# Low halves of batch 2's squared hidden rows on GpSimd instead of VectorE, with new orders of steps

**Profile.** The page is one execution under the profiler, slowest core; times in us unless marked ns, Lnnn a source line. Parts: engine busy times, 40 slices in busy tenths (PEclk is TensorE's granted clock), DMA queues, the critical chain, the costliest instruction groups (busy, mean ns, idle before and its releaser), DMA issues.

```text
span 286.9 us, 5727 instructions; the slowest of 8 cores (285.8 to 286.9 us)
## 1 busy us (share of the span) xinstructions
PE 251.2 (88%) x1996; PEld 187.0 (65%) x1996; DVE 240.6 (84%) x645; ACT 216.3 (75%) x358; POOL 89.9 (31%) x251
## 2 busy tenths in 40 slices
PE   0982963767999899999998999999999999999993
PEld 0561622654556688675667886667888767788882
DVE  2489989968998999799499989998998994778684
ACT  2247668968699979779988785769898879877671
POOL 6000957216774153155501104432111025120000
PEclk9998699597999999999999999999999999999999
DMA  6999967000000300000030000100000100000101
GB/s 139 318 297 322 308 151 90 4 0 1 2 0 8 31 2 2 0 2 1 2 37 2 1 2 0 39 2 0 1 1 2 39 0 2 2 1 2 39 1 37
DMA packets 22478, 13.59 MB, mean 47 GB/s; under 512 B 17777, under 2 KB 21297, under 8 KB 21938
## 3 DMA queue, kind: packets, MB, share of 16 engines
q1 hardware_dynamic: 22450, 13.23, 18.1%
HBM read 12.18 MB, written 1.05 MB: 46 GB/s over the span
## 4 chain that ended last, share of the span: by engine, by line
DVE 39%; PE 32%; ACT 15%; issue 8%; POOL 3%; DMA 1%; POOLq 0%; DVEq 0%; ACTq 0%
PE ps L1288 7%; PE ps L1271 6%; DVE q_pad L1997 5%; PE ps L1095 4%; DVE hid L1944 3%; DVE prod_sb L878 3%; DVE x_all L2122 3%; ACT probs L1356 2%; PE ps L1294 2%; ACT q_t L1356 2%; DVE st L1949 2%; PE ps L1045 2%; PE ps L1063 2%; DVE raw_kv L878 1%; PE ps L1199 1%
## 5 line engine op out<-in xcount | busy, mean ns | idle before, releaser
L1641 POOL TENSOR_SCALAR_AFFINE_SELECT probs<-probs 128x256 f32<-128x256 f32 (+1 forms) x48 | 24.7, 529 | 34.8 <-ACT probs L1356 33.5
L1294 PE MATMUL ps<-moe_sb,relu_sb 128*128 128x256 f32 x144 | 34.0, 384 | 0.1
L2122 DVE SCALAR_TENSOR_TENSOR x_all<-ps,gate,x_all 128x256 f32<-128x256 f32 x64 | 27.9, 478 | 5.8 <-PE ps L1294 3.6
L1997 DVE TENSOR_REDUCE q_pad<-ps 128x2 f16<-128x512 f32 (+1 forms) x48 | 29.6, 691 | 0.0
L1294 PEld LDWEIGHTS ps<-moe_sb,relu_sb 128*128 128x128 f32 x144 | 26.6, 190 | 4.4 <-issue 1.0
L1271 PE MATMUL ps<-y_hi,moe_sb 128*128 128x256 f16 x192 | 28.9, 273 | 0.0
L1356 ACT ACTIVATE probs<-ps 128x512 f32<-128x512 f32 x48 | 25.0, 598 | 0.3
L1512 ACT ACTIVATE relu_sb<-relu_sb 128x512 f32<-128x512 f32 x36 | 22.7, 630 | 1.1
L1271 PEld LDWEIGHTS ps<-y_hi,moe_sb 128*128 128x128 f16 x192 | 18.1, 98 | 3.2 <-issue 0.8
L1288 PE MATMUL ps<-moe_sb,h_hi 128*128 128x256 f16 x128 | 19.3, 273 | 0.9 <-DVE h_lo L2102 0.9
L1356 ACT ACTIVATE q_t<-ps 128x1024 f16<-128x1024 f16 x16 | 16.0, 1018 | 4.0 <-PE ps L1086 4.0
(11 more groups left out here) (240 smaller groups left out, 657.9 us busy)
## 6 DMA issues: line engine op xcount, KB each, us to landing
moe_sb<-in_moe_t SPq DMA_DIRECT2D x2, 2304.0 KB, 19.9
probs<-in_w_t SPq DMA_DIRECT2D x2, 1024.0 KB, 9.4
x_all<-in_x SPq DMA_DIRECT2D x4, 256.0 KB, 11.9
ctx_all<-in_ctx_in SPq DMA_DIRECT2D x4, 256.0 KB, 7.1
v_all<-in_ctx_in SPq DMA_DIRECT2D x8, 128.0 KB, 5.6
out_x<-x_all SPq DMA_DIRECT2D x4, 256.0 KB, 2.2
wkv_sb<-in_wkv_t SPq DMA_DIRECT2D x1, 512.0 KB, 7.5
b_sb<-in_b SPq DMA_DIRECT2D x1, 512.0 KB, 8.3
```

Source lines behind the costliest of these rows:

```text
L1294: last = mm(down_ps[:, t * 256:(t + 1) * 256], relu_sb[:, g % HIDDEN_BUFFERS, m, t * 128:(t + 1) * 128], moe2_sb[:, m, at:at + 256], start ...
L1641: g.affine_select(out=diagonal, in_=diagonal, compare_op=ALU.is_ge, fill=0.0, base=0, pattern=[[0, len(heads)], [1, 128]], channel_multipl ...
L1997: drained(Bb, v.tensor_reduce(o, Bb.bank(it, ("row_max", n))[:, :].rearrange("p (h k) -> p h k", k=w), AX.X, ALU.max, negate=True))
L2122: last = v.scalar_tensor_tensor(sums, down_ps[:, n * 256:(n + 1) * 256], w, sums, ALU.mult, ALU.add)
```

**Starting point.**

| | before |
|---|---|
| median of three runs | 289.32 us (288.95 to 289.37) |
| the profiled execution | 288.67 us |
| its span, slowest of 8 cores | 286.9 us (cores 285.8 to 286.9) |
| busy: TensorE (PE) | 251.2 us, 88% |
| busy: VectorE (DVE) | 240.6 us, 84% |
| busy: ScalarE (ACT) | 216.3 us, 75% |
| busy: GpSimd (POOL) | 89.9 us, 31% |

**Task.**

```python
# x and ctx: 32 sequences of 256 tokens x 256 channels; four residual steps
x = x + tanh(g_xattn[0]) * spectral_attention(layernorm(x), ctx)    # FFTs, quaternion products
x = x + tanh(g_ffn[0])   * bit_ffn(layernorm(x))                    # ternary weights, 256 -> 1024 -> 256
x = x + tanh(g_xattn[1]) * causal_attention(layernorm(x), ctx, ctx) # 16 heads of 16
x = x + tanh(g_ffn[1])   * moe(layernorm(x))

def moe(x):          # 8 experts, the best 2 of each token count, and a shared ninth (cfc, cproj)
    logits = x @ gate_w.T
    _, idx = top_k(logits + lb_bias, 2)
    w = sigmoid(logits at idx);  w = w / (sum(w) + 1e-6)
    hidden = square(relu(einsum('nd,ehd->neh', x, w1)))
    expert_out = einsum('neh,edh->ned', hidden, w2)
    shared = square(relu(x @ cfc.T)) @ cproj.T
    return sum over the chosen experts of w * expert_out, + shared
```

**Modification.** GpSimd gets nine steps, e2 low0 to low8: it makes the low halves of batch 2's experts, and signals them with a semaphore of its own, s_h_lo_pool. VectorE keeps those of batch 3. TensorE's down products and ScalarE's reuse of the hidden buffers wait on the one or the other. The four lists of steps are written anew; no step leaves a list but VectorE's e2 low0 to low8, and the filler matmuls (two in each spin step) get a third step, spin2. Here are the early part and the end of TensorE's list, the end of VectorE's, the end of GpSimd's, and the code.

```diff
@@ -83,23 +83,23 @@
 
 
 ORDER_PE = """
-w1 spin0
-a0 ctx
-w1 spin1
-a0 proj_kv
-p0 ident
-a0 keys dft proj_q nyquist
+w1 spin0 spin1
+a0 ctx proj_kv keys dft proj_q nyquist
 p0 wsum
 a1 ctx
 h0 inverse
 a1 proj_kv
 f0 int1_T ffn1_0 ffn1_1
-a1 keys dft
+a1 keys
+w1 spin2
+a1 dft
 f0 int2_T ffn2
 a1 proj_q nyquist
-b0 query_T0 mask0 mask1 query_T1 max0 max1 mask2 mask3 max2 max3
+b0 query_T0 query_T1 mask0
+p0 ident
+b0 mask1 max0 max1 mask2 mask3 max2 max3
 a2 ctx
-b0 shift0 mask4 mask5 max4 exp0 max5
+b0 shift0 mask4 max4 mask5 exp0 max5
 a2 proj_kv
 b0 exp1 exp2 shift1
 h1 inverse
...
-e1 up7 up8
+e1 down5 down6
 b2 logits
+e1 up8
 f3 int2_T ffn2
 e2 up0 up1
 e1 down7 down8
-b3 mask0 mask1 query_T0 query_T1
+e2 down0
+b3 query_T0
 e2 up2
-b3 max0 max1
-e2 down0 up3
-b3 mask2 max2
-e2 down1
-b3 mask3 max3 shift0 mask4 max4 mask5 exp0 max5 exp1
+b3 mask0 query_T1 mask1 mask2 max0 max1 max2
+e2 up3 down1
+b3 mask3 max3 shift0 mask4 mask5 max4 exp0 max5 exp1
 e2 up4
 b3 exp2 shift1
 e2 down2 down3
 b3 exp3 mix0 exp4 exp5
 e2 up5 up6
-b3 mix1
-e2 up7
-b3 heads
-e2 down4 down5 up8 down6
+b3 mix1 heads
+e2 up7 down4 down5 up8 down6
 b3 moe
 e2 down7
 b3 logits
 e3 up0 up1 up2
 e2 down8
-e3 down0 up3 down1 up4 down2 up5 up6 down3 down4 up7 down5 up8 down6 down7 down8
+e3 down0 up3 up4 down1 down2 up5 up6 down3 up7 down4 down5 up8 down6 down7 down8
 """
 ORDER_ACT = """
...
 e0 down8
-b2 max3 max4 max5
-e1 rank down0
+h3 ham1
+b2 max0 max1 max2 max3
+p0 wlo4
+b2 max4 max5
 h3 ham2
-p0 wlo4
-h3 ham3 spectrum
-p0 vlo0
+e1 down0
+h3 ham3
+e1 rank
+h3 spectrum
+p0 wlo5
 e1 gates down1
-p0 wlo5
+p0 wlo6
 h3 x1
-f3 centre
+f3 centre int1
 e1 down2
-f3 int1
-p0 wlo6
 b2 heads
 f3 ffn1_0
 p0 wlo7
 e1 down3
+b2 y
 f3 amax0 ffn1_1
+p0 wlo8
 e1 down4
-p0 vlo1
-b2 y
-p0 wlo8
 f3 amax1
+p0 vlo0
 e1 down5
 f3 int2
+b2 logits low
+e2 rank
+p0 vlo1
 e1 down6
-b2 logits
-p0 vlo2
-e2 rank
-b2 low
 f3 ffn2
 b3 qstats
 e2 gates
 b3 qpad
 e1 down7 down8
-e2 low0 low1
-b3 max0 max1
-p0 vlo3
 e2 down0
-b3 max2
+p0 vlo2
+b3 max0 max1 max2
 e2 down1
 b3 max3 max4 max5
-e2 low2 low3 down2
-p0 vlo4
-e2 down3
-p0 vlo5
-e2 low4 low5
-p0 vlo6
+p0 vlo3
+e2 down2 down3
+p0 vlo4 vlo5 vlo6
 b3 heads
-e2 low6
 p0 vlo7
 b3 y
-e2 low7
+e2 down4
 b3 low
+e2 down5 down6 down7
 p0 vlo8
-e2 down4
+e3 low0
+e2 down8
+e3 down0
 b3 logits
-e2 down5 down6 low8
-e3 low0
-e2 down7
-e3 rank low1 low2
-e2 down8
-e3 low3 down0 low4 gates down1 down2 low5 down3 low6 down4 low7 down5 down6 low8 down7 down8
+e3 low1 low2 rank low3 gates down1 down2 low4 low5 down3 down4 low6 down5 low7 down6 low8 down7 down8
 """
 ORDER_POOL = """
 a0 stats nyquist
...
@@ -531,7 +516,14 @@
 f3 centre
 b2 y
 f3 int2_cols
-b3 qpad exp0 exp1 exp2 exp3 exp4 exp5 y
+b3 qpad
+e2 low0 low1 low2 low3
+b3 exp0 exp1 exp2
+e2 low4
+b3 exp3 exp4 exp5
+e2 low5
+b3 y
+e2 low6 low7 low8
 """
...
@@ -1275,7 +1268,10 @@
                     if u < FIRST_16:
                         pe.wait_ge(s_sq, g + 1)
                     else:
-                        pe.wait_ge(s_h_lo, g - ROUND * FIRST_16 + 1)
+                        if u == FIRST_16:
+                            pe.wait_ge(s_h_lo_pool, k + 1)
+                        else:
+                            pe.wait_ge(s_h_lo, g - ROUND * (FIRST_16 + 1) + 1)
                         if u == FIRST_16:
                             pe.wait_ge(s_v_lo, k + 1)
                     wait_free("e", u, ("down", k))
@@ -1497,7 +1493,11 @@
                     if g - HIDDEN_BUFFERS < ROUND * FIRST_16:
                         act.wait_ge(s_down, g - HIDDEN_BUFFERS + 1)
                     else:
-                        act.wait_ge(s_h_lo, g - HIDDEN_BUFFERS - ROUND * FIRST_16 + 1)
+                        old = g - HIDDEN_BUFFERS - ROUND * FIRST_16
+                        if old < ROUND:
+                            act.wait_ge(s_h_lo_pool, old + 1)
+                        else:
+                            act.wait_ge(s_h_lo, old - ROUND + 1)
                 act.wait_ge(s_up, g + 1)
                 hidden = relu_sb[:, g % HIDDEN_BUFFERS].rearrange("p m n -> p (m n)")
                 back = 1.0 if first(u) else moe_back[:, k:k + 1] if u < FIRST_16 else RELU_MAX / (16.0 * W_UP * Y_UP)
@@ -1654,8 +1654,15 @@
                     pw(RSTD, VE, 0).then_inc(s_cols_b, 1)
                     counts["pool_b_seen"] = link_b.k
 
-            def expert(it, kind, k):
-                pass
+            def expert(u, kind, k):
+                if kind != "low":
+                    return
+                g_ = u * ROUND + k
+                hidden, part = relu_sb[:, g_ % HIDDEN_BUFFERS], g_ % 2
+                pool.wait_ge(s_sq, g_ + 1)
+                if k >= 2:
+                    pool.wait_ge(s_down, g_ - 1)
+                g.tensor_tensor(h_lo[:, part], hidden, h_hi[:, part], ALU.subtract).then_inc(s_h_lo_pool, 1)
 
             def prepare(name):
                 if name == "norms":
@@ -2095,7 +2102,7 @@
                     rank_experts(u)
                 if kind == "gates":
                     gates(u)
-                if kind == "low" and u >= FIRST_16:
+                if kind == "low" and u > FIRST_16:
                     part = u * ROUND + k - ROUND * FIRST_16
                     hidden = relu_sb[:, (u * ROUND + k) % HIDDEN_BUFFERS].rearrange("p m n -> p (m n)")
                     dve.wait_ge(s_sq, u * ROUND + k + 1)
```

More of the change, by code:

```diff
@@ L113 @@
 a2 nyquist
-b0 moe
 a3 ctx
-b0 logits
-e0 up0 up1 up2 down0
+b0 moe logits
+e0 up0 up1 up2 down0 up3
 f1 int2_T
-e0 up3
+e0 down1
 f1 ffn2
-e0 up4 down1 down2
+e0 down2 up4
+p0 norms
 h2 inverse
[L123 to L130, removed]
+b1 query_T0 query_T1 mask0 mask1 mask2 max0 max1 max2
+e0 up5 up6 down3
+b1 mask3 max3 shift0
 f2 int1_T
-b1 exp0 mask5 max5 exp1 exp2
+b1 mask4 max4 exp0 mask5 max5 exp1 exp2
 f2 ffn1_0
@@ L136 @@
 b1 exp3 mix0 exp4 exp5
+e0 down5 down6
+b1 mix1
 f2 ffn1_1
-e0 down5
-b1 mix1
-e0 down6
 b1 heads
@@ L150 @@
 e0 down7
-b2 query_T0 query_T1
-e1 up1 up2
-b2 mask0 mask1 mask2 max0 max1 max2
+e1 up1
+e0 down8
+b2 query_T0 query_T1 mask0 mask1 mask2 max0 max1
+e1 up2
+b2 mask3
 a3 nyquist
+b2 max2 max3
 e1 up3
-e0 down8
-b2 mask3 max3 shift0 mask4 mask5 max4 exp0 max5 exp1
+b2 shift0 mask4 mask5 max4 exp0 max5
 e1 down0
-b2 exp2 shift1
-e1 down1
+b2 exp1 exp2 shift1
+e1 up4 down1
 b2 exp3 mix0 exp4
-e1 up4
 h3 inverse
@@ L173 @@
 f3 ffn1_1
-e1 down4 down5 down6
+e1 up7 down4
 b2 moe
-e1 up7 up8
+e1 down5 down6
 b2 logits
+e1 up8
 f3 int2_T ffn2
@@ L201 @@
 e2 down8
-e3 down0 up3 down1 up4 down2 up5 up6 down3 down4 up7 down5 up8 down6 down7 down8
+e3 down0 up3 up4 down1 down2 up5 up6 down3 up7 down4 down5 up8 down6 down7 down8
 """
 ORDER_ACT = """
[L205 to L208, removed]
+a0 split sig ctx proj_kv keys dft proj_q
+p0 small sums
 a0 nyquist
 p0 round0 round1 round2 round3 ternary0
-a1 ctx sig
+a1 ctx
+f0 centre
+a1 sig
 p0 ternary1
-f0 centre int1 int1_T gelu0
+a1 split
+f0 int1 int1_T
 a1 proj_kv
-f0 gelu1
+f0 gelu0 gelu1
 a1 query
-p0 ternary2
 a2 sig
-p0 ternary3
+p0 ternary2 ternary3
 f0 int2 int2_T
-a1 keys dft proj_q
+a1 keys dft
+a2 split
+a1 proj_q
 b0 qpad
@@ L224 @@
 a1 nyquist
[L225 to L228, removed]
+b0 query_T0 query_T1
+p0 ssq1 ssq2 ssq3
+b0 shift0
 a2 ctx
 b0 exp0
-p0 ssq5 ssq6
-a2 split
-p0 ssq7
+p0 ssq4 ssq5 ssq6 ssq7
 a2 proj_kv
@@ L243 @@
 a2 dft
+p0 ssq8
 f1 int1_T
-p0 ssq8 ssq9 ssq10
+p0 ssq9 ssq10 ssq11
 a2 proj_q
@@ L249 @@
 a2 nyquist
+p0 ssq12
 a3 ctx
 f1 gelu1
-p0 ssq11
-e0 up0
+e0 up0 up1
+b0 logits
+e0 up2
+p0 ssq13
 f1 int2
-e0 up1 up2
+p0 ssq14
 f1 int2_T
-p0 ssq12
-b0 logits
+p0 ssq15 ssq16 ssq17
+a3 split
 e0 up3 up4
-p0 ssq13 ssq14 ssq15
 b1 qpad
-p0 ssq16 ssq17
 a3 query
@@ L265 @@
 f2 centre
-e0 up5
+e0 up5 up6
+p0 whi0
 f2 int1
-e0 up6
-a3 split
-p0 whi0
 b1 shift0
@@ L274 @@
 p0 whi1
-b1 exp3 mix0 exp4 exp5
+b1 exp3
+p0 whi2
+b1 mix0 exp4 exp5
 f2 gelu0
@@ L278 @@
 f2 gelu1
-p0 whi2
+p0 whi3
 a3 proj_kv
@@ L283 @@
 f2 int2_T
-b1 moe logits
+b1 moe
+p0 whi4
+b1 logits
 a3 proj_q
-e0 up7
+e0 up7 up8
 b2 qpad
-e0 up8
-e1 up0
-p0 whi3
+e1 up0 up1
 b2 query_T0 query_T1
-e1 up1 up2
+e1 up2
 a3 nyquist
+b2 shift0
 e1 up3
[L295 to L299, removed]
+b2 exp0 exp1
+p0 whi5
+b2 exp2 shift1
+p0 vhi0
+b2 exp3
+e1 up4
+b2 mix0
+p0 whi6
+b2 exp4 exp5
 f3 centre
-e1 up4
-p0 whi6
 b2 mix1
-f3 int1
+p0 whi7
+f3 int1 int1_T
 e1 up5
-p0 whi7
-f3 int1_T gelu0
+f3 gelu0
 e1 up6
@@ L310 @@
 f3 gelu1
-p0 vhi2
 b2 moe
 e1 up7
+p0 vhi1
 f3 int2 int2_T
+e1 up8
 b2 logits
-e1 up8
-p0 vhi3
 e2 up0
@@ L320 @@
 e2 up1
-b3 query_T0 query_T1
-e2 up2 up3
+b3 query_T0
+p0 vhi2
+e2 up2
+b3 query_T1
+e2 up3
 b3 shift0
-p0 vhi4
+p0 vhi3
 b3 exp0 exp1 exp2 shift1
 e2 up4
+p0 vhi4
 b3 exp3 mix0 exp4 exp5
-p0 vhi5
-e2 up5
+p0 vhi5 vhi6
 b3 mix1
-p0 vhi6 vhi7
-e2 up6 up7
+p0 vhi7
+e2 up5 up6 up7
 b3 moe
@@ L335 @@
 e2 up8
-e3 up0 up1 up2 up3 up4
+e3 up0 up1 up2 up3
 b3 logits
-e3 up5 up6 up7 up8
+e3 up4 up5 up6 up7 up8
 """
 ORDER_DVE = """
-a0 stats sig
+a0 stats split
 p0 warm
```

(105 more changed lines are left out.)

**Forecast.** TensorE was taken to bound the kernel from about 216 us, with VectorE the fullest engine beside it before that. 289.3 us less 0.5 (tail), 0.7 (VectorE's time moved) and 0.4 (early) gave 287.7 us, range 284.8 to 290.6.

**Outcome.** Slower: a run takes 6.8% more time than it did.

The changed kernel takes 310.91 us (median of four runs, 306.73 to 311.19) against 289.25 us before (288.95 to 289.37): 7% slower, ratio 1.068 (1.055 to 1.081). The forecast was 287.7 us.

A forecast was written before the change was run, and what follows sets the result against it.

The forecast's parts named there:

- its sum: Whole kernel: 289.3 less 0.5 in the tail, 0.7 of VectorE's time moved behind 216 us and 0.4 early, gives 287.7 us.
- VectorE's low halves lie off the path; moving them is worth at most 0.9 us.: Past 100 us: TensorE waited for a low half only once, 0.9 us, so moving nine subtractions directly gains at most that.
- The estimate of one (1.25 us): GpSimd's low halves: one needs 1.25 us, for twice the elements in each partition of a 64x256 that took 624 ns.
- the low half then comes about 0.55 us later, but I expect it hidden: Between an up product and its down product: the new order keeps other TensorE steps there, hiding the 0.55 us delay.
- VectorE's room: The stretch the nine subtractions leave: VectorE was busy only 7.21 and 8.30 us of 10 there, so it had room.
- The rest must come from the orders: Beyond the subtractions' direct worth: gains come from new step orders, 0.7 us of VectorE's time moved and 0.4 us early.
- VectorE's moved splits: Behind 216 us: VectorE's room takes one or two down-weight splits (vlo) that stood earlier, 0.747 us each; counted as 0.7 us.
- the filler product: Early stretch: spin2 is put in and part of TensorE's 5.1 us wait may go; the early term is 0.4 us.
- the term for the early part (less 0.4): Early stretch: 0.4 us gained, with spin2 put in and part of the 5.1 us wait perhaps gone, against possible new waits.
- The wait of 5.1 us for ScalarE's q_a: TensorE in 14 to 100 us: waits 5.1 us at one place for q_a; part of it may go.
- The strongest way to the other side: Batch 3: in-order GpSimd holds masking behind low halves; attention and down products slip some 2 us, 291.3 us; slower, chance 0.26.

**Why the prediction was wrong.**

**The main cause, which the prediction had not seen.** TensorE's granted clock falls to 0.81 of full speed for 159 us on both cores of a pair; in the first result 14 of 16 pairs had it and took 303.1 to 309.5 us, and those without it 286.1 to 288.5 us. The step of the prediction that failed is its sum, which adds up waits and moved work at the durations of the kernel before and so takes the granted clock as unchanged. The clock went from a mean of 0.97 to 0.87 or 0.88, and 24.6 us more of busy TensorE came of it.

**What sets it off.** In the later runs it is mostly one step of the new order: batch 0's transposes for the experts now come behind batch 3's ctx product and no longer ahead of it. Moved alone in the kernel before, that step brought the drop in 6 of 8 executions and a median of 308.84 us, beside 0 of 17 for the untouched kernel. Put back alone in the changed kernel, it took the median from 310.98 us (drop in 8 of 8) to 289.94 us (drop in 1 of 9), on the same chip. For the first result itself this isn't shown: in its traced execution six cores fell at 41 to 42 us and two at about 81 us, ahead of the step, which comes up there at about 99 us. What set off those drops stays open.

**Why the step does it** is argued, not shown. Traced, it moves a light stretch of TensorE: 0.73 us idle and 1.03 us of 8-column products now stand right ahead of 24 dense float32 matmuls, where it was 0.96 us of the small products with eight dense ones ahead of them. The other engines did nearly the same in both. But the drops at 42 us came behind eight float32 matmuls (proj_kv) with 1.57 us of idle time ahead of them, and the kernel before has 1.24 us of idle time ahead of the same matmuls and no drop, so a light stretch alone doesn't tell one from the other. Core 1 after, then core 1 before (start, duration, idle before):

```profile
36.81 3.67 PE L1123 MATMUL ps<-wkv_sb,dc_t 128*128 128x512 f32 x8 [1.57 <-issue]
...
36.99 3.67 PE L1130 MATMUL ps<-wkv_sb,dc_t 128*128 128x512 f32 x8 [1.24 <-issue]
```

**The size.** 159 us at 0.81 take about 159 x 0.19 = 30 us of full-speed time from TensorE (an estimate). In the part up to 100 us TensorE also waits for others and hides some of it (before, it was busy for 12.6 to 15.6 us of each 20 between 20 and 80 us): traced cores whose clock fell at 42 us took 303 to 306 us, at 81 us 308 to 309, at 105 us 307 to 308, cores without the drop some 287. The Trainium skill, "TensorE: Matmul & The Clock Gate", Part 1, tells of a peak-current limiter that takes the clock to 13/16 once three cores of a die run dense matmuls, for the whole die and for as long as the load lasts. The 0.81 of the rows agrees with 13/16. The rest doesn't: here single pairs fell while the other six cores stayed at 0.97, and each of the 16 traced drops lasted 159 us.

**"VectorE's low halves lie off the path; moving them is worth at most 0.9 us."** The direction was wrong by itself. With the nine subtractions given to GpSimd and no other step moved, the kernel was 0.68% slower (0.56 to 0.80%), about 2 us, and TensorE waited 1.6 us for one of GpSimd's halves. The estimate of one (1.25 us) was good: 1.16 to 1.18 us, against 0.71 us on VectorE. What failed was "the low half then comes about 0.55 us later, but I expect it hidden". That half came late less for its length than for its place: its input was ready at 252.61 us, and GpSimd did batch 3's norm step first and began it at 254.21 us. VectorE's room was also read from the wrong stretch, 260 to 280 us, in which batch 3's halves run. Batch 2's ran from 225.2 to about 261 us, where VectorE was full up to 235 us (9.91 of 10 us).

**"The rest must come from the orders": less 1.1 us from VectorE's moved splits and the filler product.** The forecast of 1.6 us in all didn't come even where the clock held: the changed kernel with the one step put back is 0.24% slower than before (0.14 to 0.35%), 0.7 us. Since GpSimd's part alone cost 2 us, the new orders seem to win back some 1.3 us of it (a difference of two runs, and the new orders also change where the halves stand). The new early lists alone were 0.35% slower than before where the clock held, so the term for the early part (less 0.4) had the wrong sign. The wait of 5.1 us for ScalarE's q_a is gone in the changed kernel with the step put back, but one of 4.7 us for VectorE's raw_kv stands near it (total, times, longest, from 14 to 100 us):

```profile
PE ps L1080 <- DVE raw_kv L1898: 4.7, 1, 4.7
PE ps L997 <- issue: 3.5, 1, 3.5
PE ps L1080 <- issue: 2.8, 1, 2.8
```

**"The strongest way to the other side": attention held up behind the low halves, 291.3 us.** With GpSimd's part alone the kernel took 291.13 us, but by another way: the trace has a low half behind batch 3's norm step and a down product that waits for it. That the sizes agree is luck. As the way in which the change itself ends slower it missed: nothing in it asked what the order does to the clock.

**What stays open.** The drops at 42 and 81 us have no shown trigger. In the later runs spans of about 304 us, which a drop at 42 us gives, were the smaller part. With the one step put back one pair of 36 still had such a span, and with the new early lists alone in the kernel before 2 of 40 had 302 to 304 us, so the early orders bring a few drops of their own. Spans near 304 us were there in 3 of 24 pairs with TensorE's early list put back and in none of 24 with the other two engines' early lists put back, which points at those two, but no single step of them was tried. With the step and those two lists put back, 2 of 48 pairs still took 307 to 308 us. Why one pair falls and another doesn't in the same execution isn't known, nor what made two executions of other kernels take 323 us.

**What to carry to other kernels.**

Look at the granted clock of every core before reading any wait: here TensorE alone was busier, by 10% for nearly the same products, and the clock was the reason and not the order's waits. An order of steps on TensorE can have a price that no sum of durations holds. Count drops over many executions, since with the moved step 2 of 8 executions looked untouched; and when they come, put single steps back, those ahead of the dense stretch in which the clock falls first. Whether it helps in general to keep idle time and tiny products away from the front of such a stretch wasn't tested by itself. And a subtraction that moves to another engine needs a look at what stands ahead of it in that engine's list and at the one consumer that is served last, not at the mean wait.

**What the runs showed of the hardware that was not expected.**

- The drop to 0.81 goes by pairs of cores (0-1, 2-3, 4-5, 6-7), both or neither in each of the 74 executions of the changed kernel and its variants. It lasted 159 us on each of the 16 traced cores that had it: from about 41.7 to 200.7 us on one, from 80.7 to 240.1 us on another, from 104.6 to 263.9 us on a third.
- Where it was looked at closely it began in or within 2 us of the end of a dense float32 stretch of TensorE: at 41.7 us behind proj_kv (36.8 to 40.5 us), at 80.7 us behind the next proj_kv (76.2 to 79.9 us), at 104.6 us in the 24 matmuls that began at 99.6 us.
- Not every drop was of that length: two executions took 323 us, with mean clocks of 0.80 to 0.82 on four cores, and one pair took 294.5 us at a mean clock of 0.93. None of these was traced.
- A low half of 128x512 took GpSimd 1,183 ns and VectorE 709 ns.
